# A graph-attention and mixture-of-experts kernel: how expert weights and token rows lie in on-chip memory when TensorE loads them

## The chip, the cores and the metric

One core of a Trainium2 chip runs the whole kernel. The metric is device time in microseconds (us) of one execution; the kernel before has a median of 697.05 us over three runs (696.43 to 697.82).

## What is computed

Two layers over 1250 tokens of 768 features, each added to its input: a graph-attention layer (12 heads of 64 features, 20000 edges) and a mixture of 32 experts of which each token takes two. The change touches the second:

```
x = x + gnn(layernorm(x), src, dst)
h2 = layernorm(x)
scores = softmax(h2 @ gate_w.T); top 2 of 32 experts, weights normalised
for each expert e:
    a = gelu(h2 @ W1[e] + b1[e])     # 768 -> 256
    a = gelu(a  @ W2[e] + b2[e])     # 256 -> 256
    z =      a  @ W3[e] + b3[e]      # 256 -> 256
    o =      z  @ Wl[e] + bl[e]      # 256 -> 768
x = x + sum over a token's two experts of weight * o
```

Everything is in fp32.

## The kernel before, in words

The work is written out by hand for each engine, with semaphores between them. In order: layer norm and projection of ten 128-row tiles; the attention over the edges (a loop over 157 edge tiles, PE line 1368); the residual, second norm and gate scores of the ten tiles; the routing (slots of 128 rows per expert); the experts; the final sum.

**Second norm.** For each tile t, DVE runs `x1_norm` (lines 864 to 880): two additions of the residual (line 869), the first sum of the block (line 873), statistics (lines 592 to 600), and line 601, which writes the normalised 128x768 tile `h2` to `xg[t % 2]`. From there SP stores it to DRAM (line 412), and PE turns it (`turn2`, lines 1425 to 1431) for the gate scores (line 1444). Between `turn2(t)` and the gate scores of t, PE computes the residual of tile t + 2 (line 1421). ACT copies the turned tile out of PSUM (line 1208), after the square root of the next tile's variance (line 1102).

**Transposes.** `transposes` (lines 1293 to 1297) turns six 128x128 pieces of a tile, which TensorE loads as its stationary operand, against an identity. The helper `chunks(a, c)` (lines 363 to 366) picks piece c of n as every n-th column from c on: with 768 columns a step of six floats (24 bytes), with 256 columns a step of two (8 bytes). In the first layer norm (`turn1`, line 1303) the pieces are slices of 128 adjacent columns.

**Experts.** Each is loaded by four DMAs of SP (`load_expert`, lines 400 to 404) into one of four slots: W1 (768 KB), W2 and W3 (256 KB each), Wl (768 KB). Partition p receives rows p * c to p * c + c - 1 of a matrix (c = 6 or 2), one run of 6144 or 2048 bytes. The load for expert e + 4 is issued when the last layer of expert e is done (line 420). POOL gathers the 128 rows of `h2` of an expert from DRAM (line 535), four experts ahead, and scatters the results (line 543).

On PE the experts overlap: `group` (lines 1510 to 1535) turns the rows of expert e + 1, computes layer 2 of e, half m = 0 of layer 1 of e + 1, layer 3 of e, half m = 1 of layer 1 of e + 1, and the last layer of e (line 1532). `layer1` (line 1499) and `layer` (line 1506) take weights as the stationary operand, through `chunks`; the last layer has the activations there. ACT and DVE copy the turned rows (lines 1228 and 966), which half m = 0 waits for. One fp32 matmul is two records in the trace; a transpose is one.

```python
  363          def chunks(a, c):
  365              n = a.shape[-1] // P
  366              return a.rearrange("p (q c) -> p c q", c=n)[:, c, :]
```

Of the kernel before, what the change touches and what calls it, by code (L numbers as in the profile page):

```python
# [15 lines left out]
P = 128  # L16
# [49 lines left out]
def gnn_moe_kernel(nc, x, src, dst, W_fc, attn_l, attn_r, W_res, gate_w,  # L66
# [29 lines left out]
    with ExitStack() as ctx:  # L96
# [266 lines left out]
        def chunks(a, c):  # L363

            n = a.shape[-1] // P
            return a.rearrange("p (q c) -> p c q", c=n)[:, c, :]

        @block.sync
        def _(sp):
            def load_x(t):  # L370
                sp.dma_start(base[0:rows(t), t, :], x[t * P:t * P + rows(t), :]).then_inc(x_in[t], 16)

            load_x(0)
            sp.wait_ge(edges_zeroed, 2)
            for k, a in enumerate((src, dst)):
                sp.dma_start(edges[:, k, :], a[0:P * P].rearrange("(t e) -> t e", e=P)).then_inc(edges_in, 16)
                sp.dma_start(edges[0:ET - P, 2 + k, :],
                             a[P * P:ET * P].rearrange("(t e) -> t e", e=P)).then_inc(edges_in, 16)
                sp.dma_start(edges[ET - P:ET - P + 1, 2 + k, 0:EREM],
                             a[ET * P:E].rearrange("(t e) -> t e", t=1)).then_inc(edges_in, 16)  # L380
            for t in range(1, NT):
                load_x(t)
            sp.dma_start(base[LAST:P, NT - 1, :], x[0:P - LAST, :]).then_inc(x_in[NT - 1], 16)

            sp.wait_ge(dmr_ready, 1)
            sp.dma_start(dm_dram[0:P * P].rearrange("(t e) -> t e", e=P), dmr[:, 0, :]).then_inc(dm_out, 16)
            sp.dma_start(dm_dram[P * P:NE * P].rearrange("(t e) -> t e", e=P), dmr[0:NE - P, 1, :])\
                .then_inc(dm_out, 16)
            sp.wait_ge(dm_out, 32)
            for k, (lo, hi) in enumerate(OC):  # L390
                sp.dma_start(ohT[:, lo:hi, :].rearrange("p t e -> p (t e)"),
                             dm_dram[lo * P:hi * P].partition_broadcast(P)).then_inc(oht_in[k], 16)
            for t in range(NT):
                sp.wait_ge(ft_ready, 4 * (t + 1))
                if t == 0:
                    sp.wait_ge(ones_set, 1)
                sp.dma_start(h_dram[t * P:(t + 1) * P, :],
                             ring[:, t * FX:(t + 1) * FX]).then_inc(h_out, 16)

            def load_expert(e, s):  # L400
                for tile, w in ((w1s, W1), (w2s, W2), (w3s, W3), (wls, Wl)):
                    w_e = w[e] if isinstance(e, int) else w[bass.ds(e, 1), :, :].squeeze(0)
                    sp.dma_start(tile[s].rearrange("p c m -> p (c m)"),
                                 w_e.rearrange("(p c) m -> p (c m)", p=P)).then_inc(w_in[s], 16)

            sp.wait_ge(wmem_free, 1)
            load_expert(0, 0)
            sp.wait_ge(attention_done, 1)
            load_expert(1, 1)
            for t in range(NT):  # L410
                sp.wait_ge(h2_ready, t + 1)
                sp.dma_start(h2_dram[t * P:(t + 1) * P, :], xg[t % 2]).then_inc(h2_out[t % 2], 16)
            sp.wait_ge(res_done, NT)
            load_expert(2, 2)
            sp.wait_ge(x1_ready, NT)
            load_expert(3, 3)
            with sp.Fori(1, NX // WSLOTS) as q:
                for s in range(WSLOTS):

                    sp.wait_ge(l4_done, q * WSLOTS + (s + 1 - WSLOTS))  # L420
                    load_expert(q * WSLOTS + s, s)
            sp.wait_ge(flag3_ready, 1)
            with sp.If(sp.value_load(flags[0:1, 2:3]) > 0):
                with sp.Fori(0, OT) as j:

                    sp.wait_ge(extra_step, j * XK + (X0 + 1))
                    e = sp.snap(sp.value_load(at_col(ov_exi[0:1, :], j)), min_val=0, max_val=NX - 1)
                    for tile, w in ((w1s, W1), (w2s, W2), (w3s, W3), (wls, Wl)):
                        sp.dma_start(tile[0].rearrange("p c m -> p (c m)"),
                                     w[bass.ds(e, 1), :, :].squeeze(0)  # L430
                                     .rearrange("(p c) m -> p (c m)", p=P)).then_inc(ex_in_w, 16)
                sp.wait_ge(extra_step, X0 + OT * XK + 1)

            for i in range(2):
                sp.wait_ge(y_out[i], 16 * (NX // 2))
            for t in range(NT + YR - 1):
                if t < NT:
                    if t >= YR:
                        sp.wait_ge(sum_ready, t - YR + 1)
                    sp.dma_start(ypair[t % YR][0:rows(t), :],  # L440
                                 y_dram[2 * t * P:2 * (t * P + rows(t)), :]
                                 .rearrange("(p k) f -> p (k f)", k=2)).then_inc(ypair_in[t % YR], 16)
                u = t - (YR - 1)
                if u >= 0:
                    sp.wait_ge(sum_ready, u + 1)
                    sp.dma_start(out[u * P:u * P + rows(u), :], base[0:rows(u), u, :]).then_inc(out_done, 16)
            sp.wait_ge(out_done, 16 * NT)
# [137 lines left out]
        def _(dve):  # L585
# [4 lines left out]
            def norm(t, xin, hout, var_ready, sd_ready, done, meanwhile=None):  # L590
                for i in range(2):
                    link(v.bn_stats(bns[:, i, :], xin[:, i * F // 2:(i + 1) * F // 2]))  # L592

                dve.wait_ge(done, t)
                link(v.bn_aggr(mv[:, :], bns[:, :, :]))
                v.tensor_scalar(ve[:, :], mv[:, 1:2], LN_EPS, None, ALU.add).then_inc(var_ready, 1)
                if meanwhile:
                    meanwhile()
                dve.wait_ge(sd_ready, t + 1)
                link(v.reciprocal(rstd[:, :], sd[:, :]))  # L600
                v.tensor_scalar(hout, xin, mv[:, 0:1], rstd[:, 0:1], ALU.subtract, ALU.mult).then_inc(done, 1)  # L601

            def norm1(t, meanwhile=None):
                dve.wait_ge(x_in[t], 16 if t < NT - 1 else 32)
# [259 lines left out]
            def x1_norm(t):  # L864
# [10 lines left out]
                if t >= 2:  # L875

                    dve.wait_ge(h2_turned, t - 1)
                    dve.wait_ge(h2_out[t % 2], t // 2 * 16)
                norm(t, base[:, t], xg[t % 2], var2_ready, sd2_ready, h2_ready,
                     (lambda: largest(t - 3)) if t >= 3 else None)  # L880

            def largest(t):
# [389 lines left out]
        def _(pe):  # L1272
# [34 lines left out]
            for t in range(NT):  # L1307
                if t + 1 < NT:
                    turn1(t + 1)
                if t == 6:  # L1310
                    pe.wait_ge(small_in, 16 * 5)
                    pe.wait_ge(first_taken, 2)
                    for c in range(C6):
                        T.transpose(banks[1][:, c * NX:(c + 1) * NX], chunks(gate_n[:, :], c), ident[0:NX, 0:NX])
                    for k in range(3):
                        for c in range(HC):
                            n = (C6 + k * HC + c) * NX
                            ins = T.transpose(banks[1][:, n:n + NX], chunks(bn[:, k, :], c), ident[0:NX, 0:NX])
                    ins.then_inc(small_turned, 1)
                pe.wait_ge(hT_ready, 2 * t + 2)  # L1320
                if t >= 2:
# [103 lines left out]
            def turn2(t):  # L1425

                pe.wait_ge(h2_ready, t + 1)
                if t:

                    pe.wait_ge(h2T_ready, 2 * t)  # L1430
                transposes(lambda c: chunks(xg[t % 2], c), h2_turned)

            residual(0)
            residual(1)
# [49 lines left out]
            def turn(e, q, s):  # L1484
# [1 line left out]
                pe.wait_ge(xg_in[s], q * 16 + 16)  # L1486
                pe.wait_ge(xgT_a, e)
                pe.wait_ge(xgT_d, e)
                transposes(lambda c: chunks(xg[s], c), xg_turned)

            def layer1(e, s, b, m, q):
                if m == 0:
# [3 lines left out]

                pe.wait_ge(g1_ready, e * 2 + (m - 1) if not isinstance(e, int) or e > 0 else 0)
                for c in range(C6):
                    ins = T.matmul(banks[m][:, 0:P], chunks(w1s[s][:, c, :], m), xgT[b][:, c, :],  # L1499
                                   start=(c == 0), stop=(c == C6 - 1))  # L1500
                ins.then_inc(l1_done, 1)

            def layer(w, xin, done):
                for m in range(HC):
                    for c in range(HC):
                        ins = T.matmul(banks[2 + m][:, 0:P], chunks(w[:, c, :], m), xin[:, c, :],  # L1506
                                       start=(c == 0), stop=(c == HC - 1))
                    ins.then_inc(done, 1)

# [32 lines left out]
            with pe.If(pe.value_load(flags[0:1, 2:3]) > 0):  # L1542
# [5 lines left out]
                with pe.Fori(0, OT) as j:  # L1548
                    n = j * XK + (X0 + 1)
                    pe.wait_ge(extra_step, n + 2)  # L1550
                    pe.wait_ge(ex_in_x, j * 16 + 16)
                    transposes(lambda c: chunks(xg[0], c), extra_step)
                    pe.wait_ge(extra_step, n + 5)
                    pe.wait_ge(ex_in_w, j * 64 + 64)
                    for m in range(HC):
                        for c in range(C6):
                            ins = T.matmul(banks[m][:, 0:P], chunks(w1s[0][:, c, :], m), xgT[0][:, c, :],
                                           start=(c == 0), stop=(c == C6 - 1))
                    ins.then_inc(extra_step, 1)
                    for k, w in enumerate((w2s[0], w3s[0])):  # L1560
                        pe.wait_ge(extra_step, n + (8 if k == 0 else 11))
                        for m in range(HC):
                            for c in range(HC):
                                ins = T.matmul(banks[2 + m][:, 0:P], chunks(w[:, c, :], m), hid[k][0][:, c, :],
                                               start=(c == 0), stop=(c == HC - 1))
                        ins.then_inc(extra_step, 1 if k == 0 else 2)
                    pe.wait_ge(extra_step, n + 15)
# [40 lines left out]
```

## Time and profile before

| | us |
|---|---|
| median of three runs | 697.05 (696.43 to 697.82) |
| the profiled execution | 695.25 |
| its span, first to last instruction | 693.4 |
| PE busy | 597.3 |
| DVE busy | 393.1 |

The span is what the rows further down measure; 1.85 us of the profiled execution lie around it. Busy time of PE overlaps itself (matmuls are pipelined, and their ends are modelled), so the spacing of the starts says more than the length of one.

### The profile page before, as it was taken

Reading aid. Unit: us, or ns where it says so; the run is one execution under the profiler, and the core shown is the slowest. Engines: PE = TensorE matmul, PEld = TensorE weight load, DVE = VectorE, ACT = ScalarE, POOL = GpSimd, SP = SyncE. Lnnn points to the kernel's source line nnn. Section 1 sums busy time; section 2 is a strip of 40 time slices with the busy share of each in tenths; the row PEclk is TensorE's granted clock in tenths of the full one; section 3 lists DMA queues with packets and bytes.
Section 4 is the critical chain, followed back from the end, with each engine's and each line's share of the span. In section 5 each row is a group of like instructions: output and inputs, shape, how many; then the busy total and the mean of one; then the engine's idle time right before and its main releaser. Section 6 shows DMA issues by size and latency. Waiting matters only on the chain.

```text
span 693.4 us, 9867 instructions
## 1 busy us (share of the span) xinstructions
PE 597.3 (86%) x3115; PEld 451.0 (65%) x3115; DVE 393.1 (57%) x848; ACT 214.3 (31%) x569; POOL 267.7 (39%) x352
## 2 busy tenths in 40 slices
PE   1873999999999999688748999999999999999830
PEld 1763555455555555488735888888888888888510
DVE  3896789698898999798584122222222222222275
ACT  0554337543443342012110332332323233332100
POOL 2305777777767771450102032333222223321100
PEclk9995999999999999878655799999999999999855
DMA  8855999989888983321522189988988888983278
GB/s 254 326 213 187 312 310 322 408 307 313 305 307 289 312 311 121 133 80 69 201 111 59 21 299 319 324 306 305 315 309 321 288 327 304 313 327 116 71 282 342
DMA packets 46584, 175.77 MB, mean 253 GB/s; under 512 B 10271, under 2 KB 10679, under 8 KB 46035
## 3 DMA queue, kind: packets, MB, share of 16 engines
q1 hardware_dynamic: 26707, 95.90, 39.5%
q0 software_dynamic: 17680, 79.05, 32.2%
q10 hardware_dynamic: 2160, 0.37, 0.3%
q8 instruction: 18, 0.29, 0.2%
q14 instruction: 19, 0.16, 0.1%
HBM read 160.64 MB, written 24.45 MB: 267 GB/s over the span
## 4 chain that ended last, share of the span: by engine, by line
PE 72%; DVE 12%; POOL 4%; DMA 4%; issue 4%; ACT 2%; ACTq 1%; DVEq 0%; SPq 0%; POOLq 0%
PE bank L1368 24%; PE bank L1499 14%; PE bank L1532 12%; PE bank L1506 9%; PE duo L1295 5%; POOL ring L505 4%; PE bank L1476 3%; DMA ring<-y 2%; DVE bns L592 2%; DMA ring<-edge_rows,si 2%; PE bank L1444 2%; PE bank L1463 1%; PE bank L1421 1%; DVE xs L1072 1%; DVE xs L873 1%
## 5 line engine op out<-in xcount | busy, mean ns | idle before, releaser
L1368 PE MATMUL bank<-ring,ohr 128*128 128x390 f32 x628 | 209.9, 495 | 6.6 <-DVE ring L736 6.6
L505 POOL DMA_INDIRECT ring<-edge_rows,si x157 | 157.5, 1003 | 80.7 <-issue 48.0
L1368 PEld LDWEIGHTS bank<-ring,ohr 128*128 128x128 f32 x628 | 119.2, 191 | 92.7 <-issue 10.1
L736 DVE TENSOR_TENSOR ring<-ring,duo 128x780 f32<-128x780 f32 x157 | 147.0, 957 | 1.2 <-ACT duo L1148 1.2
L543 POOL DMA_INDIRECT y<-ring,so x32 | 32.8, 1025 | 173.5 <-DVE ring L981 126.4
L981 DVE TENSOR_SCALAR ring<-bank,slot_v 128x384 f32<-128x384 f32 x32 | 19.8, 617 | 118.0 <-PE bank L1532 118.0
L976 DVE TENSOR_SCALAR ring<-bank,bT 128x128 f32<-128x128 f32 x64 | 22.4, 350 | 83.3 <-PE bank L1506 79.4
L1295 PEld LDWEIGHTS duo<-ident,ring 128*128 128x128 f32 x312 | 48.7, 218 | 19.2 <-DVE ring L601 8.2
L1295 PE MATMUL duo<-ident,ring 128*128 128x128 f32 x312 | 52.7, 309 | 8.9 <-DVE ring L601 6.7
L1234 ACT ACTIVATE ring<-bank,bT 128x128 f32<-128x128 f32 x64 | 23.5, 368 | 103.5 <-PE bank L1499 103.5
L1499 PE MATMUL bank<-ring,aggw 128*128 128x128 f32 x384 | 54.0, 294 | 0.8 <-DVE ring L966 0.8
L1137 ACT ACTIVATE ohr<-iota_p,ndm 128x128 f32<-128x128 f16 x157 | 49.7, 387 | 6.6 <-DVE flags L701 6.6
L1499 PEld LDWEIGHTS bank<-ring,aggw 128*128 128x128 f32 x384 | 49.9, 205 | 2.4 <-issue 1.4
L1532 PE MATMUL bank<-aggw,ring 128*128 128x384 f32 x128 | 44.0, 487 | 0.4 <-DVE ring L976 0.4
L535 POOL DMA_INDIRECT ring<-h,gi x32 | 33.7, 1054 | 25.8 <-POOL gi L532 25.8
L1148 ACT ACTIVATE duo<-z 128x48 f32<-128x48 f32 (+1 forms) x40 | 8.5, 212 | 96.6 <-DVE z L731 96.6
L1506 PE MATMUL bank<-ring,aggw 128*128 128x128 f32 x256 | 35.5, 282 | 0.5 <-ACT ring L1245 0.5
L1228 ACT ACTIVATE ring<-duo 128x384 f32<-128x384 f32 x32 | 15.7, 491 | 64.8 <-PE duo L1295 64.8
L1506 PEld LDWEIGHTS bank<-ring,aggw 128*128 128x128 f32 x256 | 33.2, 198 | 0.9 <-ACT ring L1245 0.6
L1532 PEld LDWEIGHTS bank<-aggw,ring 128*128 128x128 f32 x128 | 23.1, 190 | 13.3 <-DVE ring L976 0.6
L748 DVE SCALAR_TENSOR_TENSOR aggw<-bank,m,aggw 128x390 f32 x56 | 30.9, 613 | 1.4 <-PE bank L1368 1.4
L1140 ACT ACTIVATE ohr<-ohr,ones_f 128x512 f32<-128x512 f32 (+1 forms) x40 | 28.6, 714 | 1.3
(200 smaller groups left out, 769.6 us busy)
## 6 DMA issues: line engine op xcount, KB each, us to landing
aggw<-in_L_ffn_W SPq DMA_DIRECT2D x16, 768.0 KB, 4.7
aggw<-in_L_ffn_Wl SPq DMA_DIRECT2D x16, 768.0 KB, 9.9
aggw<-in_L_ffn_W SPq DMA_DIRECT2D x32, 256.0 KB, 6.2
ring<-y SPq DMA_DIRECT2D x9, 768.0 KB, 7.9
ring<-in_L_ffn_W SPq DMA_DIRECT2D x8, 768.0 KB, 4.5
ring<-in_L_ffn_Wl SPq DMA_DIRECT2D x8, 768.0 KB, 9.4
hres<-in_L_ffn_W SPq DMA_DIRECT2D x8, 768.0 KB, 4.6
hres<-in_L_ffn_Wl SPq DMA_DIRECT2D x8, 768.0 KB, 10.3
```

The source lines that it names most:

```text
L505: g.indirect_dma_start(ring[:, j % SLOTS * FX:(j % SLOTS + 1) * FX], None, h_dram, bass.IndirectOffsetOnAxis(si[:, j:j + 1], 0), bounds_ch ...
L535: g.indirect_dma_start(xg[b], None, h2_dram, bass.IndirectOffsetOnAxis(gi[b][:, 0:1], 0), bounds_check=token_bound, oob_is_err=False).then ...
L543: g.indirect_dma_start(y_dram, bass.IndirectOffsetOnAxis(so[b][:, 0:1], 0), ys[b], None, bounds_check=row_bound, oob_is_err=False).then_in ...
L736: v.tensor_tensor(G[:, k, :, 1:DX], G[:, k, :, 1:DX], w.unsqueeze(2).broadcast_to([P, H, D1]), ALU.mult).then_inc(mult_done, 1)
L748: v.scalar_tensor_tensor(a, pair(g, i), m[:, g:g + 1], a, ALU.mult, ALU.add)\
L1137: a.activation(ohr[:, j % SLOTS, :], iota_p[:, :], ACT.Abs, bias=ndm[:, j:j + 1])\
L1140: a.activation(ohr[:, batch_slots(b), :], ohr[:, batch_slots(b), :], ACT.Relu, scale=-1.0, bias=ones_f[:, 0:1]).then_inc(oh_ready, 1)
L1295: ins = T.transpose(duo[:, c // 3, P * (c % 3):P * (c % 3) + P], tile(c), ident[:, :])
L1368: ins = T.matmul(pair(g, i), ohr[:, j % SLOTS, :], G[:, j % SLOTS, i * HH:(i + 1) * HH, 1:DX], start=(j == GROUPS[g]), stop=(j == GROUPS[g ...
L1499: ins = T.matmul(banks[m][:, 0:P], chunks(w1s[s][:, c, :], m), xgT[b][:, c, :], start=(c == 0), stop=(c == C6 - 1))
L1506: ins = T.matmul(banks[2 + m][:, 0:P], chunks(w[:, c, :], m), xin[:, c, :], start=(c == 0), stop=(c == HC - 1))
L1532: ins = T.matmul(banks[4 + i][:, 0:F // 2], hid[2][b][:, c, :], wls[s][:, c, i * F // 2:(i + 1) * F // 2], start=(c == 0), stop=(c == HC - 1))
```

## The change

A new helper `part(a, c)` takes 128 adjacent columns, and takes the place of `chunks` wherever TensorE loads expert weights, expert rows, tiles of `h2` or the three small bias tables. So that the products stay the same, inner features are regrouped: block c of 128 hidden features stands for features c * 128 to c * 128 + 127 in place of every second one. W2, W3 and Wl are loaded with row c * 128 + p to partition p (two runs of 1024 or 3072 bytes per partition); W1 as before. `h2` is written by DVE in another order: feature q * 6 + c at column c * 128 + q, so that in the order in which the instruction goes the address steps by 128 floats (512 bytes) from one element to the next. `gate_w`'s transposes keep `chunks`.

```diff
+        def part(a, c):
+            return a[:, c * P:(c + 1) * P]
+        def load_weight(tile, w_e, in_, c):
+            if c == C6:
+                return nc.sync.dma_start(tile.rearrange("p c m -> p (c m)"), w_e.rearrange("(p c) m -> p (c m)", p=P)).then_inc(in_, 16)
+            return nc.sync.dma_start(tile, w_e.rearrange("(c p) m -> p c m", p=P)).then_inc(in_, 16)
...
                 for tile, w in ((w1s, W1), (w2s, W2), (w3s, W3), (wls, Wl)):
...
-                    sp.dma_start(tile[s].rearrange("p c m -> p (c m)"),
-                                 w_e.rearrange("(p c) m -> p (c m)", p=P)).then_inc(w_in[s], 16)
+                    load_weight(tile[s], w_e, w_in[s], tile[s].shape[1])
...
-                v.tensor_scalar(hout, xin, mv[:, 0:1], rstd[:, 0:1], ALU.subtract, ALU.mult).then_inc(done, 1)
+                v.tensor_scalar(hout, xin if len(hout.shape) == 2 else xin.rearrange("p (q c) -> p q c", c=C6),
+                                mv[:, 0:1], rstd[:, 0:1], ALU.subtract, ALU.mult).then_inc(done, 1)
...
-                norm(t, base[:, t], xg[t % 2], var2_ready, sd2_ready, h2_ready,
+                norm(t, base[:, t], xg[t % 2].rearrange("p (c q) -> p q c", c=C6), var2_ready, sd2_ready, h2_ready,
...
-                            ins = T.transpose(banks[1][:, n:n + NX], chunks(bn[:, k, :], c), ident[0:NX, 0:NX])
+                            ins = T.transpose(banks[1][:, n:n + NX], part(bn[:, k, :], c), ident[0:NX, 0:NX])
...
-                transposes(lambda c: chunks(xg[t % 2], c), h2_turned)
+                transposes(lambda c: part(xg[t % 2], c), h2_turned)
...
-                transposes(lambda c: chunks(xg[s], c), xg_turned)
+                transposes(lambda c: part(xg[s], c), xg_turned)
...
-                    ins = T.matmul(banks[m][:, 0:P], chunks(w1s[s][:, c, :], m), xgT[b][:, c, :],
+                    ins = T.matmul(banks[m][:, 0:P], part(w1s[s][:, c, :], m), xgT[b][:, c, :],
...
-                        ins = T.matmul(banks[2 + m][:, 0:P], chunks(w[:, c, :], m), xin[:, c, :],
+                        ins = T.matmul(banks[2 + m][:, 0:P], part(w[:, c, :], m), xin[:, c, :],
```

The branch for experts with more than 128 tokens is changed in the same way; it isn't run with these inputs.

## Rows read from the trace of the kernel before

**Rows 1.** The page, part 4: the chain that ended last, by line.

```profile
PE bank L1368 24%; PE bank L1499 14%; PE bank L1532 12%; PE bank L1506 9%; PE duo L1295 5%; POOL ring L505 4%; PE bank L1476 3%; DMA ring<-y 2%; DVE bns L592 2%; DMA ring<-edge_rows,si 2%; PE bank L1444 2%; PE bank L1463 1%; PE bank L1421 1%; DVE xs L1072 1%; DVE xs L873 1%
```

**Rows 2.** Stretches: length, busy PE, PEld, DVE, ACT, POOL, PEclk, DMA share, GB/s.

```profile
300.00:360.00 60.00, 42.69 (x262) 39.69 (x260) 48.28 (x141) 12.74 (x42) 6.76 (x8) 0.70 0.34 127
450.00:500.00 50.00, 50.00 (x331) 43.16 (x329) 11.03 (x24) 15.26 (x36) 15.31 (x26) 1.00 0.89 307
```

**Rows 3.** Timeline of one expert: start, us, engine, line, [idle before].

```profile
481.72 1.68 PE L1499 MATMUL bank<-ring,aggw 128*128 128x128 f32 x12
...
484.17 1.58 PE L1499 MATMUL bank<-ring,aggw 128*128 128x128 f32 x12
...
488.17 0.94 PE L1295 MATMUL duo<-ident,ring 128*128 128x128 f32 x6
488.95 1.11 PE L1506 MATMUL bank<-ring,aggw 128*128 128x128 f32 x8
489.15 0.56 DVE L966 COPY ring<-duo 128x384 f32<-128x384 f32 x1
...
489.92 0.38 SPq L403 DMA_DIRECT2D aggw<-in_L_ffn_Wl  x1
489.94 1.68 PE L1499 MATMUL bank<-ring 128*128 128x128 f32 x12
```

**Rows 4.** Timeline of PE where the stationary operand is contiguous: first norm, residual.

```profile
20.08 1.51 PE L1295 MATMUL duo<-ident,ring 128*128 128x128 f32 x6 [1.05 <-ACT hres L1107]
...
23.85 0.82 PE L1295 MATMUL duo<-ident,ring 128*128 128x128 f32 x6
24.51 1.52 PE L1326 MATMUL bank<-bdx,hres 128*128 128x132 f32 x12
...
305.73 1.50 PE L1421 MATMUL bank<-bd,hres 128*128 128x128 f32 x12
```

**Rows 5.** Weight loads, matmuls by line: ns min/median/max. First norm, experts, experts, residual.

```profile
L1295 PEld LDWEIGHTS duo<-ident,ring x60: 138/141/370, 17.3 to 44.0; 128*128 128x128 f32 x60
...
L1295 PEld LDWEIGHTS duo<-ident,ring x174: 209/236/239, 405.1 to 637.0; 128*128 128x128 f32 x174
...
L1499 PE MATMUL bank<-ring,aggw x348: 280/281/381, 407.2 to 639.7; 128*128 128x128 f32 x174
...
L1421 PE MATMUL bank<-bd,hres x12: 275/275/275, 305.7 to 307.0; 128*128 128x128 f32 x12
```

**Rows 6.** The norm's last step, two strided or short DVE operations, and line 869's waits.

```profile
302.92 1.09 DVE L601 TENSOR_SCALAR ring<-xs,mv,rstd 128x768 f32<-128x768 f32 x1
308.04 0.68 DVE L601 TENSOR_SCALAR ring<-xs,mv,rstd 128x768 f32<-128x768 f32 x1
...
L860 DVE TENSOR_SCALAR rden<-aggw 128x120 f32<-128x120 f32 x1 | 0.3, 271 | 0.4 <-DVE aggw L748 0.4
L944 DVE TENSOR_SCALAR slot_f<-slot_v 128x32 f32<-128x32 f32 x1 | 0.2, 180 | 0.0
...
  PE bank L1421: 1.1, 3
```

**Rows 7.** PE at the end of the second norm.

```profile
338.27 2.77 PE L1444 MATMUL bank<-gateT,ring 128*128 128x32 f32 x12 [2.15 <-ACT ring L1208]
340.85 1.52 PE L1295 MATMUL duo<-ident,ring 128*128 128x128 f32 x6
```

**Rows 8.** DMA: queues (packets, MB, share) and landings, 450 to 500 us; ACT's queue.

```profile
q1 hardware_dynamic: 3470, 12.68, 75.6%
...
aggw<-in_L_ffn_Wl SPq DMA_DIRECT2D x4, 768.0 KB, 10.2
...
q10 hardware_dynamic: 2160, 0.37, 0.3%
```

**Rows 9.** What SP waited for, 400 to 650 us.

```profile
SPq L403 <- PE bank L1532: 163.2, 27, 6.4
```

More of the change, by code:

```diff
@@ L366, in chunks @@
             return a.rearrange("p (q c) -> p c q", c=n)[:, c, :]
+        def part(a, c):
+            return a[:, c * P:(c + 1) * P]
+        def load_weight(tile, w_e, in_, c):
+            if c == C6:
+                return nc.sync.dma_start(tile.rearrange("p c m -> p (c m)"), w_e.rearrange("(p c) m -> p (c m)", p=P))                    .then_inc(in_, 16)
+            return nc.sync.dma_start(tile, w_e.rearrange("(c p) m -> p c m", p=P)).then_inc(in_, 16)
         @block.sync
@@ L428, in _ @@
                     for tile, w in ((w1s, W1), (w2s, W2), (w3s, W3), (wls, Wl)):
-                        sp.dma_start(tile[0].rearrange("p c m -> p (c m)"),
-                                     w[bass.ds(e, 1), :, :].squeeze(0)
-                                     .rearrange("(p c) m -> p (c m)", p=P)).then_inc(ex_in_w, 16)
+                        load_weight(tile[0], w[bass.ds(e, 1), :, :].squeeze(0), ex_in_w, tile[0].shape[1])
                 sp.wait_ge(extra_step, X0 + OT * XK + 1)
@@ L1551, in _ @@
                     pe.wait_ge(ex_in_x, j * 16 + 16)
-                    transposes(lambda c: chunks(xg[0], c), extra_step)
+                    transposes(lambda c: part(xg[0], c), extra_step)
                     pe.wait_ge(extra_step, n + 5)
@@ L1556, in _ @@
                         for c in range(C6):
-                            ins = T.matmul(banks[m][:, 0:P], chunks(w1s[0][:, c, :], m), xgT[0][:, c, :],
+                            ins = T.matmul(banks[m][:, 0:P], part(w1s[0][:, c, :], m), xgT[0][:, c, :],
                                            start=(c == 0), stop=(c == C6 - 1))
@@ L1563, in _ @@
                             for c in range(HC):
-                                ins = T.matmul(banks[2 + m][:, 0:P], chunks(w[:, c, :], m), hid[k][0][:, c, :],
+                                ins = T.matmul(banks[2 + m][:, 0:P], part(w[:, c, :], m), hid[k][0][:, c, :],
                                                start=(c == 0), stop=(c == HC - 1))
```

## The prediction

> **What bounds the kernel now.** I read the chain that ended last first, to see which engine's lines carry the time. Beside the edge loop (line 1368, untouched) these are lines 1499, 1532 and 1506, PE's expert layers: 14%, 12% and 9% of the span, with 5% for all transposes [rows 1]. Then the busy time by stretch. From 450 to 500 us PE is busy all 50 us at a granted clock of 1.00, 2.4 GHz, while DVE and ACT stand mostly idle; the DMA engines are busy for 0.89 of the time [rows 2]. So the experts are bound by PE, with DMA not far behind. The second norm is another matter: in the 60 us from 300 on DVE is busy 48.3 us, PE runs at a mean clock of 0.70, and one DVE instruction after the other sets the pace [rows 2]. The change takes from PE in the first stretch and puts work on DVE in the second.
>
> An expert lasts from one layer-1 start to the next, 481.72 to 489.94, 8.22 us [rows 3]. In it PE issues 6 transposes, 24 records of layer 1, 16 of layers 2 and 3, and 8 of the last layer, whose stationary operand is already contiguous.
>
> **Transposes of expert rows.** With a step of 24 bytes, six take 488.95 - 488.17 = 0.78 us up to the next group's first matmul [rows 3]; with adjacent columns, in the first norm, 24.51 - 23.85 = 0.66 us [rows 4]. The weight loads say why: 236 ns against 141 ns [rows 5]. Gain 0.12 us per expert.
>
> **Layers 1 to 3.** Twelve records with the 8-byte step take 1.58 us [rows 3]; less the last one's 281 ns [rows 5] and over 11 intervals, that is 0.118 us from start to start. The residual's twelve, of the same shape and with contiguous weights, take 1.50 us [rows 4], so (1.50 - 0.275)/11 = 0.111 us [rows 4, 5]. The difference, unrounded 0.0067 us, is worth 0.27 us over 40 records, if the step is its cause.
>
> The Trainium skill, "SBUF — State Buffer", Specifications (TRN2), says that full bandwidth needs at least two hits on a 16-byte line. Two floats 8 bytes apart share such a line, so by that rule the weights lose nothing today and only the transposes gain. The rows differ from it, 0.118 against 0.111; I go by the rows and keep the rule's outcome as a rival.
>
> **What becomes late next.** Half m = 0 of layer 1 waits for DVE's copy of the turned rows: 489.15 to 489.71, and line 1499 starts at 489.94, 1.77 us after the first transpose [rows 3]. With the change PE would be there after 0.66 + 8 x 0.111 = 1.55 us, but the copy chain moves only with the transposes, to 1.65 us. So the eight records of layer 2 in between gain nothing: 32 records x 0.0067 = 0.21, plus 0.12, gives 0.33 us per expert, and a period of 7.89 us. At the lower clock, 1.2 GHz, nothing is gained: six transposes take 1.51 us with contiguous columns and 1.52 us without [rows 4, 7]. Part of the first expert runs so, and the last one has no successor to turn; I count 31 x 0.33 = **10.2 us** gained. Were the copy no limit, it would be 31 x 0.39 = 12.1 us.
>
> **The write of h2.** Line 601 takes 0.68 us for 768 elements, and 1.09 us in the first three tiles, of which 302.92 is the last [rows 6]. With the change each element goes 512 bytes from the one before. The trace has no such write. Its nearest row is a strided read: line 860, 120 elements 260 bytes apart, takes 271 ns, and line 944, 32 contiguous ones, 180 ns [rows 6], so 91/88 = 1.03 ns per element. If the fast form of line 601 takes two elements at a step and the slow one a single one, the 0.41 us between them are 384 steps, and 0.27 us of either is fixed; 0.27 + 768 x 1.03 ns = 1.06 us. The lower end is no change, 0.68. For the upper end I stretch the slow form by what a step costs PE's weight loads: 1.09 x 236/141 = 1.82 us [rows 5, 6]. I take 1.06 us, the nearest row: 0.38 us more for seven tiles, and for the first three half of what the upper end would add, 0.37. All of it is on DVE's chain, except in the last tile: its transposes (340.85) queue behind the gate scores of the tile before, which wait for ACT until 338.27 and take 2.77 us [rows 7]. Hence 6 x 0.38 + 3 x 0.37 = 3.4 us; of DVE's 1.1 us of waiting for the residual in three tiles [rows 6] a later DVE eats 0.9. **2.5 us** lost; between the ends, 0 to 7.9 (6 x 1.14 + 3 x 0.73 - 1.1).
>
> The Trainium skill, "Vector Engine (DVE) Microarchitecture Reference", section 5.2, speaks against the change here: a destination that hops at every element is given as 1.71 ns per element (4 KiB hops) to 2.5 ns (96 bytes), against 1.05. An estimate from its figures is 1.6 to 2.2 us for line 601, thus 6 to 11 us lost. No row shows such a write.
>
> **DMA.** The bytes stay. W2, W3 and Wl come in 768 runs in place of 384; 24 more per engine and expert. ACT's queue moved 2160 packets of 0.37 MB in 0.3% of 16 engines' span: 15 ns for 171 bytes; SP's needs 0.756 x 50 x 16/3470 = 174 ns for 3654 [rows 8]. A line through both leaves 7 ns per packet whatever its size; above 15 ns it can't be. So 0.17 us (0 to 0.36) on top of 0.89 x 8.22 = 7.3 us: 7.5 to 7.7 of 7.89 us. And loads run ahead: Wl, issued at 489.92, lands 10.2 us later at 500.1 [rows 3, 8], while its slot is used again two experts on, at 489.94 + 2 x 8.22 = 506.4: 6.3 us to spare, 5.6 after. SP's loads waited for PE alone [rows 9]. I count nothing.
>
> **Edits that cost nothing.** The h2 tiles' own transposes get faster in a stretch that DVE paces. The six bias transposes lie in the first norm, once. SP's issue time is covered by its waits for PE [rows 9].
>
> **Sum.** -10.2 + 2.5 = -7.7 us. The profiled execution's 695.25 (span 693.4 and 1.85 around it) becomes 687.6; the median shown, 697.05, stands 1.8 above it, and becomes **689.4 us**.
>
> **Rivals.**
> - *The write of h2 is far dearer* (chance 0.20). For it: DVE has no slack in that stretch [rows 2], and PE shows that single hopping floats can cost two thirds more [rows 5]. Against: line 860's hops cost less [rows 6]. At 1.82 us per tile 7.9 us go: 697.05 - 10.2 + 7.9 = 694.7. By the figures of the Trainium skill, "Vector Engine (DVE) Microarchitecture Reference", section 5.2, it would be some 693 to 698.
> - *The DMA engines become the bound* (0.15), slower than before. If a busy share of 0.89 is already all that they give in this mix, an expert's transfers take 8.22 x 7.47/7.3 = 8.41 us, with 15 ns per packet 8.63; say 8.5. Over 28 loads PE's lead of 0.61 us adds up to 17; less the 5.6 to spare, PE waits 11.5 us near the end: 697.05 - 7.7 + 11.5 = 700.8 (698.3 to 704.4). It decides from 7.89 + 5.6/28 = 8.09 us per expert on. For it: the Wl load lands after more than a period [rows 3, 8]. Against: SP's waits [rows 9].
> - *The layers don't gain* (0.08): the 0.118 us has another cause than the step, and the change does only half of what it says. 31 x 0.12 = 3.7 gained, 2.5 lost: 695.8. The rule of the Trainium skill, "SBUF — State Buffer", Specifications (TRN2), comes to this. For it only that the two lines differ in more than the step; line 1326, contiguous and with 132 columns, comes to about 0.113 us [rows 4] all the same.
>
> **How the numbers follow.** My forecast has 0.57; its own range is 685 (12.1 us gained, no cost on DVE) to 692 (10.2 gained, twice the cost). A measurement of this kernel tells about 0.2%, 1.4 us, from no change. Faster: 0.57, most of the first rival (0.17) and some of the third (0.03), 0.77. Within 0.2%: the rest of the third, the milder cases of the second, and a write of h2 somewhat above its upper end, 0.11. Slower: the second rival for the most part, 0.12. The range, 685 to 698, leaves out most of the second rival and a little at the bottom.
>
> **What would show it.** Right: transposes of line 1295 in the experts at 141 ns per load and 0.66 us for six; twelve records of line 1499 in about 1.50 us; a gap of some 0.1 us before line 1499, ended by DVE's copy; a period near 7.9 us; line 601 at about 1.1 us and the second norm 2 to 3 us longer; DMA share near 0.95, and no wait of PE for a load. Wrong: waits of line 1499 for a load of weights late in the loop (second rival), line 601 above 1.5 us (first), layers still at 0.118 us (third).

## The result, and the profile after

| | before | after |
|---|---|---|
| median, us | 696.95 (696.43 to 697.82, four runs) | 688.76 (688.13 to 689.22, four runs) |
| ratio, 95% interval | | 0.9883 (0.9867 to 0.9898) |
| the profiled execution, us | 695.25 | 689.22 |
| its span, us | 693.4 | 687.4 |
| PE busy, DVE busy, us | 597.3, 393.1 | 589.7, 395.1 |

The changed kernel is 8.2 us faster by the medians. The two profiled executions lie only 6.0 us apart: that of before lies under its four runs, that of after is the highest of its four. A later set of runs of the same kernel gave 688.77 (ratio 0.9895, 0.9878 to 0.9912).

First the chain that ended last, by line; lines 1507, 1514 and 1540 are the former 1499, 1506 and 1532 [rows 1].

```profile
PE bank L1376 24%; PE bank L1507 14%; PE bank L1540 12%; PE bank L1514 8%; POOL ring L512 4%; PE duo L1303 4%; PE bank L1484 4%; DVE bns L599 2%; DMA ring<-y 2%; DMA ring<-edge_rows,si 2%; DVE aggw L877 1%; DVE xs L881 1%; PE bank L1471 1%; PE bank L1452 1%; DVE xs L1080 1%
```

The order is the old one; layers 2 and 3 fell from 9% to 8% and the transposes from 5% to 4% of a shorter span. Then the second stretch of [rows 2], with the same columns.

```profile
450.00:500.00 50.00, 49.67 (x345) 42.09 (x344) 11.46 (x26) 15.60 (x37) 16.35 (x28) 1.00 0.93 321
```

The experts are still PE's: 49.67 of 50 us, at the full clock. But the missing 0.33 us is new, and it is where the forecast loses a little. DMA is at 0.93, near the 0.95 forecast.

The period of an expert can be read from the chain of waits: the last layer is in it once per expert (start, length). Before, rows over four experts, as many as one round of the loop holds:

```profile
469.30 2.58 PE bank L1532 x8
...
485.75 2.58 PE bank L1532 x8
493.97 2.58 PE bank L1532 x8
502.28 2.58 PE bank L1532 x8
```

and after:

```profile
468.37 2.58 PE bank L1540 x8
476.27 2.58 PE bank L1540 x8
484.24 2.58 PE bank L1540 x8
492.15 2.58 PE bank L1540 x8
500.29 2.58 PE bank L1540 x8
```

Four periods fell from 32.98 to 31.92 us, so the mean from 8.245 to 7.98. The four aren't alike: 7.90, 7.97, 7.91 and 8.14. Before, only the last of these four stood out, with 8.31 against 8.22.

PE's timeline of a normal and of the late expert (columns as in [rows 3]):

```profile
486.66 0.82 PE L1303 MATMUL duo<-ident,ring 128*128 128x128 f32 x6
487.32 1.06 PE L1514 MATMUL bank<-ring,aggw 128*128 128x128 f32 x8
488.31 1.60 PE L1507 MATMUL bank<-ring 128*128 128x128 f32 x12
...
490.64 1.50 PE L1507 MATMUL bank<-ring 128*128 128x128 f32 x12
...
494.56 0.82 PE L1303 MATMUL duo<-ident,ring 128*128 128x128 f32 x6
495.22 1.05 PE L1514 MATMUL bank<-ring 128*128 128x128 f32 x8
496.46 1.60 PE L1507 MATMUL bank<-ring,hres 128*128 128x128 f32 x12 [0.18 <-issue]
```

and DVE's in the same time:

```profile
486.98 0.62 DVE L989 TENSOR_SCALAR ring<-bank,slot_v 128x384 f32<-128x384 f32 x1 [3.57 <-PE bank L1540]
487.52 0.56 DVE L974 COPY ring<-duo 128x384 f32<-128x384 f32 x1
...
495.11 0.62 DVE L989 TENSOR_SCALAR ring<-bank,slot_v 128x384 f32<-128x384 f32 x1 [3.80 <-PE bank L1540]
495.64 0.55 DVE L974 COPY ring<-duo 128x384 f32<-128x384 f32 x1
```

The six transposes take 0.66 us, twelve records of line 1507 1.50 us, and layer 1 starts 488.31 - 486.66 = 1.65 us after the first transpose: all three as forecast. In the late expert it is 496.46 - 494.56 = 1.90 us. There DVE starts line 989 (the second half of the expert's output, in the program ahead of the copy) 0.55 us after the first transpose in place of 0.32. The copy of line 974, behind it in DVE's queue, starts 0.42 us after PE has gone on to line 1514 (495.64 - 495.22); in the normal expert it is 0.20.

What stands in front of a late line 989 is in DVE's own queue. In the loop a register instruction of line 988 works out the value of a wait. It comes once in the first and once in the third expert of each of the loop's six rounds. The first round is written out ahead of the loop and has none:

```profile
L988 DVEq ALU_OP  x12: 40/42/50, 430.8 to 606.6; - x12
```

```profile
414.76 0.82 PE L1303 MATMUL duo<-ident,ring 128*128 128x128 f32 x6
414.96 0.62 DVE L989 TENSOR_SCALAR ring<-bank,slot_v 128x384 f32<-128x384 f32 x1 [3.57 <-PE bank L1540]
```

In the late expert it starts at 494.77, 0.33 us ahead of line 989; in the third of a round it is 0.20 us, and that is the period of 7.97. In the first and the last round, which are written out, line 989 starts 0.20 us after the first transpose and the periods are 7.90, but for the last expert, which has no successor to turn. No run takes these instructions out; that they hold line 989 up is read from their order in the trace.

The weight loads and matmuls in the experts (ns min/median/max), against 236 and 281 in [rows 5]:

```profile
L1303 PEld LDWEIGHTS duo<-ident,ring x174: 138/141/145, 406.5 to 630.6; 128*128 128x128 f32 x174
...
L1507 PE MATMUL bank<-ring,aggw x360: 274/275/373, 408.5 to 635.3; 128*128 128x128 f32 x180
```

At the lower clock the step makes no difference to the last tile's six transposes, as forecast. At a granted clock of 0.50 (1.2 GHz) in both kernels they take 1.52 us before [rows 7] and after:

```profile
342.74 1.52 PE L1303 MATMUL duo<-ident,ring 128*128 128x128 f32 x6
```

The row at 20.08 in [rows 4], which the prediction takes for the lower clock, doesn't show it: the profile gives a granted clock of 1.00 there.

The second norm: its last step in the first three tiles and in the other seven, and what line 877 waited for (the former 601 and 869, [rows 6]).

```profile
L608 DVE TENSOR_SCALAR ring<-xs,mv,rstd x3: 1498/1505/1515, 292.1 to 303.4; 128x768 f32<-128x768 f32 x3
...
L608 DVE TENSOR_SCALAR ring<-xs,mv,rstd x7: 1096/1110/1143, 309.2 to 339.6; 128x768 f32<-128x768 f32 x7
...
  PE bank L1429: 0.2, 1
```

The write costs 0.42 us more in three tiles and 0.43 in seven, and DVE's waits for the residual are gone but for 0.2 us. From tile to tile it costs less. Two successive tiles, from the start of the first addition to the start of the next tile's, with no wait between, before and after:

```profile
303.93 1.01 DVE L869 TENSOR_TENSOR aggw<-aggw,bank 128x384 f32<-128x384 f32 x2
308.64 1.01 DVE L869 TENSOR_TENSOR aggw<-aggw,bank 128x384 f32<-128x384 f32 x2
```

```profile
310.16 1.07 DVE L877 TENSOR_TENSOR aggw<-aggw,bank 128x384 f32<-128x384 f32 x2
315.24 1.03 DVE L877 TENSOR_TENSOR aggw<-aggw,bank 128x384 f32<-128x384 f32 x2
```

That is 4.71 and 5.08 us. Over all such tiles the means are 4.72 and 5.06, so 0.34 us more, and 0.31 (5.32 to 5.63) in the first tiles. By the records the next addition starts 0.23 us ahead of the write's end, in place of 0.08, so a part of the longer write is hidden.

DMA from 450 to 500 us, SP's queue, and SP's waits in the experts, against [rows 8, 9]:

```profile
q1 hardware_dynamic: 6196, 13.36, 79.5%
...
SPq L375 <- PE bank L1540: 152.9, 27, 6.1
```

Packets went from 3470 to 6196, bytes up by 5.4% (12.68 to 13.36 MB) and the share by 5.2% (75.6 to 79.5). The share followed the bytes, not the packets. SP still waits for PE alone.

### The profile page after: what moved, and what is told of

The parts are those of the page before. It is cut to its first block, busy times and chain, and to the rows that moved or that the text cites. A ratio compares the mean times of both kernels' runs of the same rounds, so it can differ in the third digit from the quotient of the medians.

```text
span 687.4 us, 9867 instructions
## 1 busy us (share of the span) xinstructions
PE 589.7 (86%) x3115; PEld 439.6 (64%) x3115; DVE 395.1 (57%) x848; ACT 214.0 (31%) x569; POOL 267.1 (39%) x352
## 4 chain that ended last, share of the span: by engine, by line
PE 70%; DVE 14%; POOL 4%; DMA 4%; issue 4%; ACT 1%; ACTq 1%; DVEq 0%; SPq 0%; POOLq 0%
PE bank L1376 24%; PE bank L1507 14%; PE bank L1540 12%; PE bank L1514 8%; POOL ring L512 4%; PE duo L1303 4%; PE bank L1484 4%; DVE bns L599 2%; DMA ring<-y 2%; DMA ring<-edge_rows,si 2%; DVE aggw L877 1%; DVE xs L881 1%; PE bank L1471 1%; PE bank L1452 1%; DVE xs L1080 1%
## 5 line engine op out<-in xcount | busy, mean ns | idle before, releaser
L1303 PE MATMUL duo<-ident,ring 128*128 128x128 f32 x312 | 50.0, 304 | 8.8 <-DVE ring L608 6.7
L1303 PEld LDWEIGHTS duo<-ident,ring 128*128 128x128 f32 x312 | 42.4, 161 | 20.9 <-DVE ring L608 7.8
L1507 PE MATMUL bank<-ring,aggw 128*128 128x128 f32 x384 | 52.0, 288 | 0.9 <-DVE ring L974 0.8
L1507 PEld LDWEIGHTS bank<-ring,aggw 128*128 128x128 f32 x384 | 47.7, 200 | 3.5 <-issue 2.4
L1514 PE MATMUL bank<-ring,aggw 128*128 128x128 f32 x256 | 33.9, 276 | 0.5 <-ACT ring L1253 0.5
L1514 PEld LDWEIGHTS bank<-ring,aggw 128*128 128x128 f32 x256 | 31.2, 192 | 0.9 <-ACT ring L1253 0.6
## 6 DMA issues: line engine op xcount, KB each, us to landing
hres<-in_L_ffn_Wl SPq DMA_DIRECT2D x8, 768.0 KB, 10.4
```

Source lines behind the costliest of these rows:

```text
L1303: ins = T.transpose(duo[:, c // 3, P * (c % 3):P * (c % 3) + P], tile(c), ident[:, :])
L1507: ins = T.matmul(banks[m][:, 0:P], part(w1s[s][:, c, :], m), xgT[b][:, c, :], start=(c == 0), stop=(c == C6 - 1))
L1514: ins = T.matmul(banks[2 + m][:, 0:P], part(w[:, c, :], m), xin[:, c, :], start=(c == 0), stop=(c == HC - 1))
```

## Experiments

The profiles are compared by stretches. "Norm" runs from the first start of line 877 (869) to the first bias matmul of line 1484 (1476), "experts" from the first start of the last layer to its last, "tail" from the bias matmuls of the end to the span's end.

| kernel | median, us | ratio to before | norm | experts | tail |
|---|---|---|---|---|---|
| before | 696.95 | | 81.73 | 253.32 | 41.4 |
| after | 688.76 | 0.9883 (0.9867 to 0.9898) | 83.78 | 244.76 | 42.2 |
| after, again | 688.77 | 0.9895 (0.9878 to 0.9912) | 83.75 | 244.79 | 42.5 |
| weights alone | 689.77 | 0.9905 (0.9884 to 0.9926) | 81.72 | 247.33 | 43.5 |
| rows alone | 696.46 | 0.9987 (0.9970 to 1.0004) | 83.31 | 250.65 | 41.7 |
| natural order | 688.51 | 0.9884 (0.9863 to 0.9905) | 82.08 | 244.76 | 39.5 |
| copy first | 684.93 | 0.9839 (0.9821 to 0.9857) | 84.02 | 242.91 | 41.0 |
| turned early | 679.31 | 0.9752 (0.9728 to 0.9775) | 83.21 | 236.09 | 41.5 |
| natural order, turned early | 677.58 | 0.9738 (0.9719 to 0.9756) | 81.93 | 236.09 | 40.5 |
| before, turned early | 689.95 | 0.9913 (0.9896 to 0.9930) | 83.38 | 247.44 | 42.6 |

For example, after: 371.60 - 287.82, 641.14 - 396.38 and 687.4 - 645.17. The kernel before ran beside each set: its medians there were 696.86 and 695.87.

**Weights alone.** `h2` is written as before, and its transposes take every sixth column again:

```diff
-                norm(t, base[:, t], xg[t % 2].rearrange("p (c q) -> p q c", c=C6), var2_ready, sd2_ready, h2_ready,
+                norm(t, base[:, t], xg[t % 2], var2_ready, sd2_ready, h2_ready,
...
-                transposes(lambda c: part(xg[s], c), xg_turned)
+                transposes(lambda c: chunks(xg[s], c), xg_turned)
```

> The weights part of the change alone: hidden features in blocks of 128, W2, W3 and Wl in two runs per partition, the rows of h2 and their transposes as before. If the 8-byte step is what made 0.118 us of a record and 0.111 is what remains, the 32 records of an expert that do not lie behind the copy gain 0.21 us, 31 x 0.21 = 6.6 us in all: about 690.5, the twelve records of layer 1 in 1.50 us, transposes at 236 ns per load as before, line 608 at 0.68 us. Rival (the layers gain nothing, all comes from the transposes): 697, no change. Rival (the smaller runs of the loads cost DMA time): above 697, with waits for weights.

Measured 689.77. The last layer in the chain of waits, and the experts' loads and matmuls:

```profile
465.86 2.58 PE bank L1540 x8
...
481.91 2.58 PE bank L1540 x8
489.94 2.58 PE bank L1540 x8
498.08 2.58 PE bank L1540 x8
```

```profile
L1303 PEld LDWEIGHTS duo<-ident,ring x168: 209/236/239, 411.4 to 629.8; 128*128 128x128 f32 x168
...
L1507 PE MATMUL bank<-ring,aggw x360: 275/275/372, 405.5 to 634.6; 128*128 128x128 f32 x180
```

The transposes still load at 236 ns, but line 1507 is at 275 ns as in the changed kernel. The normal period is 8.03 us, the late one 8.14. W1 is loaded from DRAM as before, so for layer 1 nothing but the step differs. The 8-byte step of the weights was the cause of 0.118 against 0.111 us, and the rival by which the layers don't gain is out: of 8.56 us that the change saves in the experts, the weights alone save 253.32 - 247.33 = 6.0.

**Rows alone.** The other half: `h2` reordered, weights loaded and used as before.

```diff
-            if c == C6:
+            if True:
...
-                    ins = T.matmul(banks[m][:, 0:P], part(w1s[s][:, c, :], m), xgT[b][:, c, :],
+                    ins = T.matmul(banks[m][:, 0:P], chunks(w1s[s][:, c, :], m), xgT[b][:, c, :],
```

> The rows part alone: h2 in the new order and its transposes on adjacent columns, weights, their loads and the hidden features as before. Theory: 0.12 us per expert from the transposes, 3.7 us in all, less about 2.0 us for the write of h2 (line 608 at 1.5 and 1.1 us): 1.7 us faster at the most, about 695.3. Rival (all of the gain is the transposes'): about 689. Rival (the write of h2 costs more elsewhere than on its own line): 697 or above.

Measured 696.46. The interval, 694.8 to 697.1 us, holds the expected 695.3 and no change as well. Its last layer in the chain of waits:

```profile
470.36 2.58 PE bank L1540 x8
...
486.63 2.58 PE bank L1540 x8
494.74 2.58 PE bank L1540 x8
503.05 2.58 PE bank L1540 x8
```

The table shows a gain of 253.32 - 250.65 = 2.7 us in the experts and 1.6 us more for the norm. A normal period is 8.11, that is 0.11 less than before, close to the 0.12 that six transposes are worth. The late one is 8.31, as before: there the faster transposes bring nothing. The two halves add up, 6.0 + 2.7 against 8.56. So the norm takes back more than half of what the rows bring, and what is left is too small to tell from no change.

**Natural order.** All weights, W1 too, are loaded with row c * 128 + p to partition p, so `h2` can be written plainly and still be loaded by adjacent columns.

```diff
-            if c == C6:
+            if False:
...
-                norm(t, base[:, t], xg[t % 2].rearrange("p (c q) -> p q c", c=C6), var2_ready, sd2_ready, h2_ready,
+                norm(t, base[:, t], xg[t % 2], var2_ready, sd2_ready, h2_ready,
...
-                        T.transpose(banks[1][:, c * NX:(c + 1) * NX], chunks(gate_n[:, :], c), ident[0:NX, 0:NX])
+                        T.transpose(banks[1][:, c * NX:(c + 1) * NX], part(gate_n[:, :], c), ident[0:NX, 0:NX])
```

> The changed kernel with the features of h2 in their natural order: W1's rows c * 128 + p to partition p, in six runs of 1024 bytes, gate weights turned from adjacent columns; line 608 writes contiguously again, all transposes stay on adjacent columns. Theory: the 2.0 us of the write come back and the loads stay hidden (768 in place of 128 pieces for W1, 40 more per engine at 7 ns, 0.28 us more of some 7.4 per expert, with a period of 7.97): about 686.8. Rival (a busy share of 0.93 is all that the DMA engines give): a longer period than 7.97, waits of line 1507 for weights, 689 or above.

Measured 688.51, with runs from 683.31 to 690.01; the profiled one was the fastest. The expected 686.8 lies just below the interval (687.3 to 690.2); the rival's longer period and its waits aren't there. Against the changed kernel the medians tell nothing apart; the stretches do: the norm is 1.7 us shorter, the experts the same to 0.01 us. SP's queue from 450 to 500 us:

```profile
q1 hardware_dynamic: 9917, 13.26, 78.6%
```

That is 60% more packets than in the changed kernel for nearly the same bytes, at no larger share (78.6% against 79.5%). The profiled run has the shortest tail of all, 39.5 us (last section). Whether the tail makes the rest of the scatter isn't shown, as the other runs have no profile.

**Copy first.** In DVE's program alone the copy of the next rows stands ahead of line 989's multiply.

```diff
-                    if not (last and s == WSLOTS - 1):
-                        turn(e + 1, 1 - b)
                     for m in range(HC):
...
+                    if not (last and s >= WSLOTS - 2):
+                        turn(e + 2, b)
                     dve.wait_ge(l4_done, e + 1)
...
             turn(0, 0)
+            turn(1, 1)
```

> The changed kernel, but in DVE's program alone the copy of the next turned rows stands ahead of the multiply of the last layer's output (line 989). If the late expert (one in four, 8.14 us) and the less late one (7.97) come from the copy that queues behind line 989 on DVE, every period becomes 7.90 us: (0.24 + 0.07) x 7 = 2.2 us less than the changed kernel, about 686.6. Rival: the turn of the four-expert loop costs PE or ACT the time; then the periods stay and the time is that of the changed kernel, 688.8.

Measured 684.93. Chain of waits:

```profile
466.46 2.58 PE bank L1541 x8
...
490.17 2.58 PE bank L1541 x8
498.10 2.58 PE bank L1541 x8
```

The 7.97 is gone, and the 8.14 is 7.93: four periods take 31.64 us in place of 31.92. So 0.21 of the extra 0.24 us came from the copy's place behind line 989, and neither PE nor ACT sets it. The experts are 1.9 us shorter, near the 2.2 expected. The median fell by 3.8, more than that. The profiles show 1.2 us of it in the tail, 0.8 between the first bias matmuls and the first last layer, and 0.65 ahead of the norm. Natural order, without this edit, has all three as short, so they aren't its work.

**Turned early.** On PE, ACT and DVE the rows of expert e + 2 are turned ahead of the last layer of e, so that the copy lies beside the last layer.

```diff
                         layer1(e + 1, s1, 1 - b, 1, q1)
+                    if not (last and s >= WSLOTS - 2):
+                        turn(e + 2, *((q, s + 2) if s < WSLOTS - 2 else (q + 1, s + 2 - WSLOTS)))
                     pe.wait_ge(z_ready, e * 2 + 2)
```

> The changed kernel with the rows of expert e + 2 turned before the last layer of e, so that ACT and DVE copy them while PE multiplies. Theory (what the layers gained before half m = 0 is lost in the wait for the copy): the gap of 0.21 to 0.45 us before line 1507 shrinks to the 0.11 of the pipeline, 0.10 to 0.34 per expert, some 0.18 on average, 5 to 6 us in all: about 683.3, period near 7.8. Rival (the next bound, DMA, lies at 7.97 already): 688 to 689, with waits for weights in place of waits for copies.

Measured 679.31, better than expected. Chain of waits, first and fifth of five rows:

```profile
465.55 2.58 PE bank L1542 x8
...
496.35 2.58 PE bank L1542 x8
```

Every period is 7.70 us. That is PE's own spacing with no gap: 0.66 for six transposes, 40 x 0.111 and 2.58 for the last layer make 7.68. Against the mean of 7.98 it is 0.28 us per expert.

**Before, turned early.** The same move on the kernel before, to see how much of the layout's worth the copy had taken.

> The kernel before with rows turned early, nothing else. PE then sets the period by its own spacing: 0.78 for six transposes, 40 x 0.118 and 2.58 for the last layer, 8.08 us in place of a mean of 8.245: 28 x 0.165 = 4.6 us less than before, some 692.3. If so, with rows turned early the layout is worth 8.08 - 7.70 = 0.38 us per expert and not the 0.27 that the change gave: the copy took a third of it. Rival: turning early is worth the same with either layout, 9.4 us: about 687.5, and the copy took nothing from the change.

Measured 689.95 (688.6 to 691.0 by the interval, on 695.87): between the two expectations. The trace decides, with the first and the last of five rows:

```profile
471.18 2.58 PE bank L1534 x8
...
503.51 2.58 PE bank L1534 x8
```

The period is 8.08, as forecast. With rows turned early in both, the layout is worth 247.44 - 236.09 = 11.35 us in the experts, without it 8.56. So the copy on DVE took 2.8 us, a quarter where a third was expected, from the change.

**Natural order, turned early.** Both edits together.

> All weights in natural row order and h2 written as before (as in e4), and rows turned early (as in e5). Period 7.70 us as in e5; the second norm and routing back to 81.6 to 81.9 us from 83.1: about 1.5 us less than e5, 677.8. Rival: W1 in runs of 1024 bytes brings 640 more packets per expert, and at 7.70 us the DMA engines become the bound: waits of layer 1 for a load late in the loop, and a time above e5's 679.3.

Measured 677.58, the fastest version, 18.3 us under the kernel before in its set (695.87). Busy time by stretch:

```profile
450.00:500.00 50.00, 50.00 (x350) 42.98 (x349) 11.88 (x25) 16.57 (x39) 15.20 (x25) 1.00 0.94 332
```

The period is 7.70 us, from 464.59 to 495.40 for four, as with the changed kernel's loads. PE is busy all 50 us, and it never waits for a load: even at this pace and with the most packets the DMA engines don't bound it.

**After, again.** The changed kernel, unedited, in the last set.

> The changed kernel itself, beside the three below. Ratio to the kernel before about 0.988 (0.987 to 0.990). Stretches expected as in the first profile: second norm and routing 83.6 us (before 81.6), routing's end to the last expert's end 272.5 (before 281.2), period 7.90, 7.97, 7.90, 8.14 us in turn.

The periods came out the same to 0.03 us, and so did the norm and the experts; the tail is 0.3 us longer.

## Why the prediction was right

The time forecast was 689.4, the measured median 688.76. Direction and mechanism hold; two terms were off in size, and partly cancel.

- *Transposes and layers.* 0.66 us for six, 1.50 for twelve records, 0.111 from start to start, all as forecast. The runs with one half of the change show that the step in the weights, not another difference of the lines, is the cause. The Trainium skill, "SBUF — State Buffer", Specifications (TRN2), asks for at least two hits on a 16-byte line for full bandwidth, and says that each cross to a new line pays a penalty. Floats 8 bytes apart give two hits, and yet the matmul records go from 281 to 275 ns without that step. So two hits were not enough here, and the reading by which they suffice is out.
- *What becomes late next.* The copy was named, with layer 1 at 1.65 us after the first transpose, and so it is in the normal expert. What the step missed: it let the copy "move with the transposes" in every expert. In the loop the copy also queues behind line 989, and where that starts late, behind a register instruction, the copy doesn't move with the transposes. So the term of 31 x 0.33 = 10.2 us measured 8.56 in the experts. With the copy ahead of line 989 the experts are 253.32 - 242.91 = 10.4 us shorter than before. Part of that was late before the change already (8.31 against 8.22), so it is no exact test of the 10.2, but the size fits.
- *The write of h2.* Forecast 1.06 us and, in three tiles, 1.46; measured 1.11 and 1.505. For the fast form the strided read of [rows 6] was a good price. The 1.46 was half of the way to the upper end and rests on no row; that it came out is luck. The step added 0.43 us to the fast form and 0.42 to the slow one. The working by two elements or one at a step doesn't give that: by it the slow form, with 1.07 ns per element, would have gained nothing. The Trainium skill, "Vector Engine (DVE) Microarchitecture Reference", section 5.2, with its 1.71 to 2.5 ns per hopping element, gave an estimate of 1.6 to 2.2 us for this write. The trace stays under that in both forms, with 1.11 and 1.505 us, the slow form by little.
- *Its loss.* Forecast 3.4 us of added work less 0.9 eaten by waits for PE, 2.5 us; between the two first profiles the norm is 2.05 longer. The term that was off is the added work: a write that is 0.43 us longer moves the next tile by 0.34, so 6 x 0.34 + 3 x 0.31 = 3.0. That leaves 0.9 eaten in this pair, as forecast. Over all ten profiles, the five with the plain write have a mean of 82.17 and the five with the reordered one 83.61, so 1.4 us. How much is eaten differs: with the plain write line 869's waits for line 1421 are 1.1 us in the profile of before, but 2.7 in that of the kernel before with rows turned early. The last tile's write costs nothing, as forecast: from its start to the first bias matmul it is 31.98 or 31.99 us in all ten.
- *DMA.* Forecast 7 ns for each added packet, inside what the cover could take. The shares show no price at all. The rival in which DMA becomes the bound is out, also at 7.70 us.
- *Sum.* -8.56 in the experts and +1.44 in the norm make -7.1. The medians show 8.2 and 7.1 in two sets: the forecast of 7.7 lies between them. That 689.4 came so near to 688.76 is in part luck: a gain 1.6 us too high and a loss 0.5 to 1.1 too high cancel in part, and the tail alone differs by up to 4 us between the profiles.

## What to carry to other kernels

A stationary operand that PE loads with a step costs time also when the step is only 8 bytes: here 7 ns of 118 from one record's start to the next, 6 us in all; with 24 bytes a load took 236 ns in place of 141. Before regrouping data on chip, see whether the DMA can bring all operands in an order that needs no reordering write: here natural order in every load cost nothing in the experts, and the reordering write gave back about half of what the rows' layout brought. After a gain on the bounding engine look at what it waits for next; here one instruction's place in DVE's queue was worth 1.9 us in the experts and turning the rows earlier 8.7.

## What the runs showed that was not expected

**The end of the kernel takes a different time in each profiled run.** Its last bias matmuls, 24 records, start 1.2 us after the last expert, and somewhere among them PE's clock falls. Timelines of that group in natural order and in weights alone:

```profile
642.00 11.34 PE L1484 MATMUL bank<-bln,hres 32*128 32x384 f32 x24 [1.19 <-DVE ring L989]
```

```profile
644.42 14.39 PE L1484 MATMUL bank<-bln,hres 32*128 32x384 f32 x24 [1.19 <-DVE ring L989]
```

The same work takes 11.34 and 14.39 us. For the second, busy time and clock by stretch:

```profile
644.40:645.90 1.50, 1.48 (x5) 0.93 (x6) 0.00 (x0) 0.00 (x0) 0.98 (x1) 0.95 0.06 16
645.90:650.00 4.10, 4.10 (x8) 2.23 (x7) 2.04 (x4) 0.00 (x0) 0.00 (x0) 0.50 0.40 116
```

After 1.2 us without work and some five records the granted clock falls from 2.4 GHz (a mean of 0.95 in the first stretch, which takes in the fall) to 1.2 GHz (0.50), and stays there, though PE is busy. In natural order, after as long a pause, it is still 1.00 at 646.0, 4 us into the group. In the changed kernel the same group took 13.71 us and, run again, 13.94, in copy first 12.78. No edit touches this group, so these up to 3 us are no work that an edit added or took away; what sets the moment of the fall isn't shown. That is more than a third of the change, and a reason to read such differences from stretches of the profile and not from one execution's time.

**Packets were free, in pieces of 1024 bytes and more.** From 3470 to 6196 to 9917 packets in 50 us SP's share of the DMA engines went 75.6%, 79.5%, 78.6%, and its MB 12.68, 13.36, 13.26: 5.96, 5.95 and 5.93% per MB.
